# Weights of keys and values divided by row blocks on other engines, guides in other banks, and a new order of calls in a decoder layer

**Profile.** One profiled execution on the slowest core, in us unless ns is written; L12 is line 12 of the kernel. 1 busy time (PEld: TensorE's weight loads), 2 busy tenths in 40 slices (PEclk: granted clock), 3 DMA queues, 4 the chain that ended last, 5 costly groups with the idle time before them and its releaser, 6 DMA issues.

```text
span 210.4 us, 3974 instructions; the slowest of 8 cores (207.0 to 210.4 us)
## 1 busy us (share of the span) xinstructions
PE 174.9 (83%) x1530; PEld 123.5 (59%) x1530; DVE 143.7 (68%) x303; ACT 149.1 (71%) x224; POOL 56.7 (27%) x84
## 2 busy tenths in 40 slices
PE   0158559899999989999999799999589959879970
PEld 0146434486577667658756578765468848745420
DVE  0466886627723297678767886677683795999984
ACT  2464789277369577799988899989676991993800
POOL 0313259997091000001032100213340431210022
PEclk9999999999999999999999999999958997999996
DMA  5999980089206000069640000000000000000022
GB/s 131 271 303 260 314 275 12 0 259 260 86 0 168 34 0 3 0 166 268 210 160 5 0 3 2 3 0 3 0 0 0 3 0 2 0 3 0 0 100 100
DMA packets 9206, 17.90 MB, mean 85 GB/s; under 512 B 1244, under 2 KB 2780, under 8 KB 8676
## 3 DMA queue, kind: packets, MB, share of 16 engines
q1 hardware_dynamic: 9188, 17.65, 28.0%
HBM read 16.60 MB, written 1.05 MB: 84 GB/s over the span
## 4 chain that ended last, share of the span: by engine, by line
PE 52%; DVE 19%; POOL 10%; ACT 8%; issue 6%; DMA 2%; POOLq 0%; DVEq 0%
PE ps_f L1667 6%; PE ps_y L1462 5%; PE ps_o L1604 5%; DVE parts L1170 4%; DVE work L1144 3%; PE ps_x L1631 2%; PE ps_f L1631 2%; PE ps_f L1483 2%; DMA x<-in_G 2%; PE ps_y L1561 2%; POOL wv L495 2%; POOL wk L495 2%; POOL sm L406 2%; ACT work L720 2%; PE ps_o L1682 2%
## 5 line engine op out<-in xcount | busy, mean ns | idle before, releaser
L452 POOL TENSOR_TENSOR parts<-oT,parts 128x256 f16<-128x256 f32 x8 | 5.3, 670 | 67.2 <-ACT parts L545 67.2
L406 POOL TENSOR_TENSOR sm<-sm,halves 128x1 f32<-128x1 f32 (+1 forms) x14 | 10.3, 738 | 43.8 <-DVE sm L959 34.5
L1081 DVE TENSOR_REDUCE nmax<-ps_x 128x2 f32<-128x512 f32 (+1 forms) x24 | 15.8, 680 | 3.1 <-PE ps_x L1537 2.3
L1667 PE MATMUL ps_f<-ctxb,w 128*128 128x256 f16 x128 | 16.8, 291 | 0.0
L561 ACT ACTIVATE q8a<-rawb,wsc 128x2048 int8<-128x2048 f32 x8 | 15.7, 1993 | 0.0
L555 ACT ACTIVATE junk8a<-rawb 128x2048 int8<-128x2048 f32 x8 | 15.2, 1899 | 0.0
L1667 PEld LDWEIGHTS ps_f<-ctxb,w 128*128 128x128 fp8e4 x128 | 13.1, 105 | 2.7 <-ACT ctxb L545 0.2
L1144 DVE SCALAR_TENSOR_TENSOR work<-ps_f,taps,work 128x255 f32<-128x255 f32 x24 | 10.3, 474 | 2.4 <-ACT work L720 2.2
L1462 PE MATMUL ps_y<-parts,wv 128*128 128x256 f16 x96 | 11.5, 273 | 0.0
L1682 PE MATMUL ps_o<-ident,work 128*128 128x128 f32 x32 | 6.0, 318 | 6.5 <-DVE hmx L1153 4.2
L932 DVE TENSOR_SCALAR w<-q8a 128x2048 fp8e4<-128x2048 int8 x8 | 9.7, 1217 | 1.8 <-ACT q8a L561 1.8
(11 more groups left out here) (274 smaller groups left out, 500.5 us busy)
## 6 DMA issues: line engine op xcount, KB each, us to landing
rawb<-in_w1T SPq DMA_DIRECT2D x4, 1024.0 KB, 7.3
rawb<-in_w2T SPq DMA_DIRECT2D x4, 1024.0 KB, 9.3
xin<-in_x SPq DMA_DIRECT2D x2, 512.0 KB, 7.8
work<-in_xn SPq DMA_DIRECT2D x2, 512.0 KB, 8.7
ctxb<-in_ctxT SPq DMA_DIRECT2D x2, 512.0 KB, 11.5
rawb<-in_WkT SPq DMA_DIRECT2D x1, 1024.0 KB, 14.0
rawb<-in_WvT SPq DMA_DIRECT2D x1, 1024.0 KB, 15.1
rawb<-in_WqT SPq DMA_DIRECT2D x1, 1024.0 KB, 14.9
```

Source lines behind the costliest of these rows:

```text
L406: return tt(dst, src, halves[:, e * TT:e * TT + src.shape[1]], ALU.pow)
L1081: dve.tensor_reduce(dst, ps_x[:, (3 * u + s) % 2].rearrange("p (g k) -> p g k", g=heads), AX.X, ALU.max).then_inc(d_mx, 1)
L1667: last = mm(banks[j % len(banks)][:, i * S:(i + 1) * S], w1[:, kt, ht * P:(ht + 1) * P], xqT[c][:, part, kt], start=(kt, part) == (0, 0), ...
```

**Starting point.**

| | before |
|---|---|
| time, median of 3 (lowest to highest) | 211.71 us (211.06 to 212.08) |
| profiled execution, its own time | 212.19 us |
| its span on the slowest core (all cores) | 210.4 us (207.0 to 210.4) |
| TensorE busy | 174.9 us (83%) |
| VectorE busy | 143.7 us (68%) |
| ScalarE busy | 149.1 us (71%) |
| GpSimd busy | 56.7 us (27%) |
| chain that ended last | TensorE 52%, VectorE 19%, GpSimd 10%, ScalarE 8% |

**Computes.**

```python
def _L0_attn_ref(embeddings, guidance_trajectories):      # guided trajectories
    diffs = embeddings[:, 1:, :] - embeddings[:, :-1, :]
    windows = diffs[:, jnp.clip(idx, 0, S - 2), :]         # the last 8 differences of each row
    mag = jnp.linalg.norm(windows, axis=-1, keepdims=True)
    normed = jnp.where(mag > EPS_MAG, windows / mag, 0.0)
    combined = pos_weights[None, :, :, None] * jnp.tanh(mag * 2.0)
    sims = cosine(normed, guidance_trajectories)
    influence = jax.nn.softmax(sims * 2.0, axis=-1) @ guidance_trajectories
    blended = 0.6 * normed + 0.4 * influence
    return (blended * combined).sum(axis=2) / jnp.maximum(combined.sum(axis=2), EPS_WSUM)

def _L0_xattn_ref(q, k, v, Wq, bq, Wk, bk, Wv, bv, Wp, bp):   # 16 heads of 32, causal
    qh, kh, vh = q @ Wq.T + bq, k @ Wk.T + bk, v @ Wv.T + bv
    attn = softmax(mask(qh @ kh.T / sqrt(32)))
    return (attn @ vh) @ Wp.T + bp

def _L0_ffn_ref(x, w1, conv_w, conv_b, w2):
    h = bit_linear(x, w1)           # inputs rounded to 8 bits, weights to -1, 0, 1
    h = silu(depthwise_conv1d(h, conv_w, conv_b))             # 3 taps along the sequence
    return bit_linear(h, w2)

x = _layernorm(x + _L0_attn_ref(x, L0_attn_guidance_trajectories))
x = _layernorm(x + _L0_xattn_ref(x, ctx_1024, ctx_1024, ...))
x = _layernorm(x + _L0_ffn_ref(x, ...))      # x (16, 256, 512), 2 sequences a core
```

**Patch.** The biases are loaded second; the key weights come as four loads of one row block each, with a semaphore for each, and other loads change place. The high parts of the key and value weights are made by ScalarE in four blocks each, the low parts by VectorE in four blocks each, where GpSimd made them; a projection's first use waits block by block. The low part of the first context moves from GpSimd to VectorE. The transposed guides are written to the two banks of `ps_y` and not to `ps_o` and `ps_z`, so the value projection waits for them to be read and the key projection no longer does. The calls of all engines stand in a new order, to the end of the kernel; cut below, the attention's middle and the lists behind it on ScalarE and VectorE are left out.

```diff
-        ps_g = ps_o, ps_z
+        ps_g = ps_y[:, 0], ps_y[:, 1]
...
+        wk_in = [sem(f"wk_in{kt}") for kt in range(DT)]
...
+        PIECES = [DT, DT, 1, 1]
...
+        def high_parts(i, kt=0):
+
+            return sum(PIECES[:i]) + kt + 1
+
+        def landed(m):
+
+            return 16 * (m // RAW + 2 - (m % RAW == 0))
...
-                    sp.wait_ge(split_done[k - 4], 1)
+                    sp.wait_ge(split_done[k - 4], PIECES[k - 4])
...
+            def load_keys(kt):
+                sp.dma_start(raw[0][:, kt * D:(kt + 1) * D], split_src[0][:, kt]).then_inc(wk_in[kt], 16)
...
             load_guides()
+            load_biases()
+            load_x(0)
             load_ident()
-            load_x(0)
             load_x(1)
-            load_taps()
+            load_keys(1)
+            load_keys(0)
             load_window()
             load_ctx(0)
-            stage(0)
+            load_keys(2)
+            load_keys(3)
+            load_ctx(1)
             stage(1)
-            load_biases()
-            load_ctx(1)
             stage(2)
+            load_masks()
+            load_taps()
             stage(3)
-            load_masks()
+            stage(4)
             stage(5)
-            stage(4)
             stage(6)
             stage(7)
             stage(8)
+            stage(10)
...
             def split_low(i):
 
-                pool.wait_ge(split_hi, i + 1)
+                pool.wait_ge(split_hi, high_parts(i))
...
+            unit_half()
             lengths(1)
-            ctx_low(0)
-            split_low(0)
+            weights(1)
             weights(0)
-            unit_half()
-            split_low(1)
+            ctx_low(1)
+            split_low(2)
             rstd_traj(0)
-            split_low(2)
-            weights(1)
-            ctx_low(1)
+            split_low(3)
             rstd_traj(1)
-            split_low(3)
             att_low(0)
...
+            def piece_high(i, kt):
+                if i:
+                    act.wait_ge(raw_in[i], 16)
+                else:
+                    act.wait_ge(wk_in[kt], 16)
+                copy(split_dst[i][:, 0, kt], raw[i][:, kt * D:(kt + 1) * D]).then_inc(split_hi, 1)
...
+            bias_high()
             guide_squares()
             guide_high()
             guide_parts()
             squares(0)
             diff_high(0)
             traj_tanh(0)
+            piece_high(0, 0)
+            piece_high(0, 1)
+            diff_high(1)
+            ctx_high(0)
             squares(1)
-            ctx_high(0)
-            diff_high(1)
+            piece_high(0, 2)
+            piece_high(0, 3)
+            traj_exp(0)
+            traj_tanh(1)
             own_high(0)
-            traj_exp(0)
             weights_high(0)
-            traj_tanh(1)
-            split_high(0)
+            proj_high("k", 0, 0)
+            own_high(1)
+            proj_high("k", 0, 1)
             window_high(0)
+            piece_high(1, 0)
+            ctx_high(1)
+            piece_high(1, 1)
+            piece_high(1, 2)
+            piece_high(1, 3)
             traj_exp(1)
-            own_high(1)
-            bias_high()
-            split_high(1)
             weights_high(1)
+            heads_even("k", 0, 0)
             split_high(2)
-            ctx_high(1)
+            split_high(3)
+            window_high(1)
+            weight_mean(0)
             traj_norm(0)
-            window_high(1)
-            proj_high("k", 0, 0)
-            proj_high("k", 0, 1)
-            proj_high("x", 0, 0)
-            split_high(3)
-            proj_high("x", 0, 1)
-            heads_even("k", 0, 0)
-            heads_even("k", 0, 1)
             proj_high("k", 1, 0)
             proj_high("k", 1, 1)
+            heads_even("k", 0, 1)
+            proj_high("x", 0, 0)
+            proj_high("x", 0, 1)
+            heads_even("k", 1, 0)
...
+            def ctx_low(b):
+                dve.wait_ge(b_chi[b], 1)
+                tt(cT[b][:, 1], ctxt[b], cT[b][:, 0], ALU.subtract).then_inc(b_clo[b], 1)
+
+            def piece_low(i, kt):
+
+                dve.wait_ge(split_hi, high_parts(i, kt))
+                tt(split_dst[i][:, 1, kt], raw[i][:, kt * D:(kt + 1) * D], split_dst[i][:, 0, kt], ALU.subtract
+                   ).then_inc(split_done[i], 1)
...
+            bias_parts()
             guide_norms()
             guide_low()
             differences(0)
             guide_parts()
+            differences(1)
             diff_low(0)
-            differences(1)
             magnitudes(0)
             blends(0)
+            diff_low(1)
+            piece_low(0, 0)
+            piece_low(0, 1)
+            ctx_low(0)
             traj_shift(0)
             traj_weights(0)
-            diff_low(1)
+            piece_low(0, 2)
+            piece_low(0, 3)
+            coefficients(0)
             magnitudes(1)
-            coefficients(0)
+            blends(1)
             own_low(0)
             weights_low(0)
-            blends(1)
+            proj_low("k", 0, 0)
+            proj_low("k", 0, 1)
+            window_low(0)
+            piece_low(1, 0)
             traj_shift(1)
             traj_weights(1)
-            window_low(0)
+            piece_low(1, 1)
+            piece_low(1, 2)
+            piece_low(1, 3)
+            heads_odd("k", 0, 0)
             coefficients(1)
-            bias_parts()
             own_low(1)
             weights_low(1)
             traj_out(0, 0)
+            v_spread(0)
             traj_out(0, 1)
             traj_moments(0)
             window_low(1)
-            proj_low("k", 0, 0)
-            v_spread(0)
-            proj_low("k", 0, 1)
-            proj_low("x", 0, 0)
-            heads_odd("k", 0, 0)
-            proj_low("x", 0, 1)
-            heads_odd("k", 0, 1)
+            proj_low("k", 1, 0)
+            proj_low("k", 1, 1)
             traj_out(1, 0)
             traj_out(1, 1)
+            heads_odd("k", 0, 1)
             traj_moments(1)
-            proj_low("k", 1, 0)
-            proj_low("k", 1, 1)
-            v_spread(1)
+            proj_low("x", 0, 0)
+            proj_low("x", 0, 1)
             heads_odd("k", 1, 0)
             proj_low("q", 0, 0)
+            v_spread(1)
+            heads_odd("q", 0, 0)
             proj_low("q", 0, 1)
             heads_odd("k", 1, 1)
-            heads_odd("q", 0, 0)
-            heads_odd("q", 0, 1)
             att_max(0, 0)
...
-                if b == 0:
-                    pe.wait_ge(prep_v, PV_GT)
-                else:
+                if b:
                     pe.wait_ge((t_a, t_d)[t][0], 1)
-                pe.wait_ge(split_done[0], 1)
                 pe.wait_ge(b_clo[b], 1)
                 pe.wait_ge(bias_v, 1)
                 mm(ps_k[t], bsel[:, 1:2].to_broadcast([P, P]), bpart[:], start=True, stop=False)
                 for kt in range(DT):
+                    if b == t == 0:
+                        pe.wait_ge(split_done[0], kt + 1)
                     for i, (l, r) in enumerate(SPLITS):
                         last = mm(ps_k[t], cT[b][:, l, kt, t * P:(t + 1) * P], wk[:, r, kt],
...
                 if b:
                     pe.wait_ge(t_a[0], 2)
                     pe.wait_ge(t_d[0], 2)
-                pe.wait_ge(split_done[1], 1)
+                else:
+                    pe.wait_ge(prep_v, PV_GT)
                 pe.wait_ge(b_clo[b], 1)
                 pe.wait_ge(bias_v, 1)
                 for ft in range(DT):
...
                     f = slice(ft * P, (ft + 1) * P)
                     mm(o, bpart[:, f], bsel[:, 2:3].to_broadcast([P, S]), start=True, stop=False)
                     for kt in range(DT):
+                        if b == ft == 0:
+                            pe.wait_ge(split_done[1], kt + 1)
...
             guide_transposed()
             diff_transposed(0)
+            diff_transposed(1)
             traj_dots(0)
-            diff_transposed(1)
             traj_sums(0)
             traj_dots(1)
+            proj_k(0, 0)
+            proj_k(0, 1)
             traj_window(0)
             traj_sums(1)
+            heads_k(0, 0, 0)
+            heads_k(0, 0, 1)
             traj_sum(0, 0)
             traj_sum(0, 1)
-            proj_k(0, 0)
-            proj_k(0, 1)
+            proj_v(0)
             traj_window(1)
-            proj_v(0)
-            proj_x1T(0, 0)
-            proj_x1T(0, 1)
+            proj_k(1, 0)
+            proj_k(1, 1)
             traj_sum(1, 0)
-            heads_k(0, 0, 0)
-            heads_k(0, 0, 1)
             traj_sum(1, 1)
             heads_k(0, 1, 0)
             heads_k(0, 1, 1)
-            proj_k(1, 0)
-            proj_k(1, 1)
+            proj_x1T(0, 0)
+            proj_x1T(0, 1)
             heads_k(1, 0, 0)
+            heads_k(1, 0, 1)
             proj_v(1)
-            heads_k(1, 0, 1)
             proj_q(0, 0)
             proj_q(0, 1)
             heads_q(0, 0, 0)
+            heads_q(0, 0, 1)
             heads_k(1, 1, 0)
```

(181 more changed lines are left out.)

59 lines of the change are left out of this document (23 added, 36 removed).

**After the run.** New time over old: 0.9579, so faster.

The changed kernel takes 202.93 us (202.48 to 204.11) against 211.72 us before: ratio 0.9579, 95% interval 0.9535 to 0.9622, or 8.8 us. Forecast were 207.2 us with a range of 203.2 to 211.2, so the way was right and the gain twice as large. Two later measurements of the same kernel gave 204.17 us (ratio 0.9634) and 205.42 us (0.9722); the experiments tell what differs. The ratios leave out executions in a slower state of the chip, so a ratio need not be the quotient of two medians.

The account below looks back on a forecast made before the run. TensorE was held back by operands in the front, where VectorE would set the end, and was itself the bound from there to about 145 us; 211.7 - 4.0 (front) - 0.5 (late) = 207.2 us, range 203.2 to 211.2.

Parts of the forecast that it names:

- How much the front gives back: 10 to 42 us: half of about 8.5 us idle TensorE, 4 us; value projection begins near 37.5, not 41.6.
- Why the front gains: Front: key and value weights' low parts move from GpSimd, 4.5 us a matrix, to VectorE, 2.8 us.
- VectorE sets the front's end: Front: VectorE, busy 23.5 of 32 us, takes 6.7 more, has 1.8 left, so it sets the end.
- From there the gain should pass through: Value projection's start to about 145 us: TensorE is the bound, so the front's 4 us should pass through.
- The pause and the clock: Late: sixteen ffn_up matmuls took 3.41 instead of 1.75 us behind the second half's norm pause; 0.5 us gained.
- The other side: Attention and feed-forward: late maximum or eviction, some 0.5 us in eight units, front's 1.5 given back; 213 us; slower 0.13.

Follow-up runs that it names:

- new late order alone: Kernel before up to the first attention call, every engine's calls in the changed kernel's order from there on; 209.14 us, ratio 0.9876.
- early order alone: Changed kernel with every engine's calls in the old order from the first attention call on; 209.56 us (ratio 0.9899), again 209.66 us (0.9924).
- last part's order: Changed kernel with the old order put back only behind the second sequence's output projection; 206.64 us, ratio 0.9761.

**Why the prediction was wrong in size.**

**How much the front gives back: right, by a guess.** The prediction counted about 8.5 us of idle TensorE between 10 and 42 us, took half of it back, and had the value projection begin near 37.5 instead of 41.6 us. It begins at 37.6 us on the mean core (before 42.0), and TensorE's idle time up to 42 us fell by 4.2 us on the slowest core. The half was taken because VectorE would have no more time to give. That was not the limit, as told below, so the good number is luck in part.

**Why the front gains: wrong.** The prediction named GpSimd's divisions, 4.5 us a matrix, as what VectorE's 2.8 us would shorten. With the divisions back on GpSimd in the new order the kernel took 204.57 us, 7.3 of 8.8 us gained; with the division alone moved to VectorE in blocks, in the old order, 211.20 us, 0.7 gained. The chain of waits showed GpSimd because it came last, behind a ScalarE that reached the key weights only at 26.59 us. But of TensorE's 5.5 us of waits between 20 and 42 us GpSimd ended 0.8 us and VectorE, with its parts of the trajectories, 4.7. The new order has ScalarE at the key weights at 18.22 us and puts the key projection into those pauses, ahead of the trajectory's window and sums. The main cause in the front is that order, with the early biases and other banks that go with it, and not the engine; the order was not tried without them.

**VectorE sets the front's end: wrong.** It was busy 28.7 of 32 us, near the 30.2 foretold, yet the chain runs through TensorE from 17.57 us but for 1.9 us, and between there and 42 us TensorE waited for VectorE 0.34 us on core 3. The step also left out that early biases cost something: VectorE begins with them at 9.79 us, and the guides' transposes began nearly 3 us later than on core 3 before.

**From there the gain should pass through: the step that failed.** The prediction took attention as bound by TensorE, so it put the new order between 42 and 145 us at nothing, and added 0.5 us for everything late. In the profiled runs the mean core is 4.4 us ahead when the value projection begins, 5.8 at the first output projection, 6.6 when the second has ended, and 7.8 at the end. The new late order alone, behind the old front, brought 2.7 us (209.14 us, ratio 0.9876). Behind the new front, on one chip, it is worth 4.2 us (209.66 against 205.42 us). So the main cause of the doubled gain is the late order, a term of 2.7 to 4.2 us where 0.5 was counted.

The early order alone brought 2.3 and 1.6 us in its two measurements (209.56 and 209.66 us). But both ran at a granted clock of 0.81 for some 7 to 15 us of the front on all cores. The same clock cost the changed kernel 1.8 us on the mean core, so about 4 us for the early order alone is the estimate, and no run shows it. The two orders bring some 1.5 us more together than apart: on the mean core the late order is worth 3.9 us behind the new front and 2.4 behind the old, though the first pair of runs had the 0.81 clock and the second had not. With the old lists behind it the new front loses 1.4 us more in pauses between 42 and 100 us, keeps a wait of 1.6 us on attention's chain of maxima, and keeps the pause that brings the clock down.

**The pause and the clock: right in kind, too small.** The prediction saw sixteen matmuls take 3.41 for 1.75 us behind a pause of 3.17 us late in the kernel, and counted 0.5 us. Before, every core had a half-clock stretch there and the slowest core two; after, none there, though five of eight cores have one some 20 us later. Filling the pause in the old kernel with useless matmuls kept the clock at 1.00 there on all cores, shortened the mean core by 0.9 us, but moved the time by 0.7 us only (ratio 0.9965, not clear of 1); three cores fell at a later pause, and the slowest of them set the end. The last part's order is worth 1.2 us by the length of that stage, at most the 2.5 us lost when it was put back. So pause and clock together are 1.2 to 2.5 us where 0.5 was counted.

**The other side: did not come.** The prediction's way to a slower kernel was a row maximum or an eviction that comes later than TensorE wants it, in each unit of attention. TensorE's idle between 75 and 130 us went from 2.3 to 0.5 us.

**What to carry to other kernels.**

A slow engine that stands in the chain of waits need not be what to speed up: look at when the work it waits for was begun, and at whom the busiest engine itself waited for. Here GpSimd's divisions stood in the chain with 9 us, but TensorE waited for them 0.8 us; the faster engine alone brought 0.7 us, and the new order without it 7.3 of 8.8 us. An order for the front and one for the rest are not two gains that add up: the old rest could not use the new front, which cost some 1.5 us. And a short pause of TensorE ahead of a dense stretch can cost twice, once itself and once by the clock, on whichever core is unlucky.

**What the runs showed of the hardware.**

TensorE's granted clock fell to half (1.2 of 2.4 GHz) on all eight cores behind a pause of 3.17 us in the kernel before, and on none behind waits of 0.68, 1.03 and 0.81 us in the changed one. Behind that kernel's later pauses it fell on five of eight: on three of the five cores with a pause of 2.20 us before the first ffn_down matmuls, and on two of the five with one of 1.69 us behind them. With the late order put back the same 3.2 us pause brought it on six of eight cores in one run and on three of eight in the other, so a pause of this length does not bring it every time. The Trainium skill, "TensorE: Matmul & The Clock Gate", section "HAM oscillation — how this bites in real kernels", says that idle gaps of TensorE bring the half clock, and that the work behind them starts slow. The trace agrees; filling the 3.17 us pause took the drop away at that place.

A third level appeared that no pause explains. The dense new front ran at a granted clock of 0.81 for some 7 to 15 us on all cores in one measurement of the changed kernel (205.42 us), on none in the two others (202.93 and 204.17 us). With the late order put back it came on all cores both times, with the divisions on GpSimd on two cores of each die. In that measurement of the changed kernel core 3 had a mean of 0.94 between 20 and 42 us, worth 22 x 0.06 = 1.3 us; over all its runs the mean core took 202.2 us, in the two other measurements 200.4. The same page, section "Seeing it yourself", tells of a peak-current limiter that takes a whole die to 13/16 of the clock once three of its cores run dense matmuls, and says that it holds while the load lasts. The level agrees (13/16 is 0.8125, and the rows show 0.81). Two things do not: here the clock was back at 1.00 while TensorE went on without a pause (busy 34.0 of 34 us from 36 to 70 us on core 3), and with the divisions on GpSimd only half of each die had it. Which chips do so, and why, no run here shows. The kernels with the old front never had it in their profiled runs, two of them (the late order alone and the division alone) on a chip where a kernel with the new front had it on all cores.
